# Moving GpSimd's long operations to other slots, and growing the lead earlier, in a fused attention and feed-forward kernel

### Which function is being tuned?

```python
Q = (x @ Wq.T).reshape(b, t, h, d)                 # t = 2048, h = 16, d = 8
latent_k, latent_v = x @ Wk_down.T, x @ Wv_down.T  # l = 64
q_lat = einsum('bthd,hdl->bthl', Q, q_to_latent)
logits = einsum('bthl,bsl->bhts', q_lat, latent_k) / sqrt(l)
attn = softmax(where(causal, logits, -1e30))
heads = einsum('bthl,hld->bthd', einsum('bhts,bsl->bhtl', attn, latent_v), v_up)
x = layernorm(x + heads.reshape(b, t, h * d) @ Wout.T)
x = layernorm(x + (fp8(x) @ fp8(weight).T + bias))
```

### Which lines change?

Chunk 1's lead goes from 20 to 24 slots, and in chunk 0 the lead grows from 16 by one slot in every four from slot 13 on. VectorE's third parts of chunk 1 move from slots 1 and 5 to slots 9 and 17, and their stores to slot 20. The function `quiet` returns the next slot of the unit that has neither a mask nor a split. The additions, scales, norms, rounding and the bias of a finished chunk are put in such slots; the bias is added in two halves, each in its own slot. The parts of chunks 2 and 3 get slots two after a unit's first.

```diff
-    LEAD = (16, 20, 28, 36)
+    LEAD = (16, 24, 28, 36)
+
+    def lead(g):
+        c = UNITS[UNIT_OF[g]][0]
+        return LEAD[c] if c else LEAD[0] + min(max(g - 13, 0) // 4, LEAD[1] - LEAD[0])
...
-        S_UP_TO[g] = min(NT, max(S_UP_TO[g - 1], min(g + 1 + LEAD[UNITS[UNIT_OF[g]][0]], S_UP_TO[g - 1] + 1 + g % 2)))
+        S_UP_TO[g] = min(NT, max(S_UP_TO[g - 1], min(g + 1 + lead(g), S_UP_TO[g - 1] + 1 + g % 2)))
...
-    SUBTRACT_AT = {1: 2, 5: 3}
-    PARTS_AT = {70: 4, 86: 5, 130: 6, 146: 7}
-
-    LAST_WEIGHTS_AT = F[3 * H + 8]
+    SUBTRACT_AT = {9: 2, 17: 3}
+
+    def quiet(g):
+        return next(s for s in range(g, NT) if s - F[UNIT_OF[s]] in range(2, SIZE[UNIT_OF[s]] - 3, 2))
+
+    PARTS_AT = {F[H] + 2: 4, F[H + 2] + 2: 5, F[2 * H + 1] + 2: 6, F[2 * H + 2] + 2: 7}
+    PART_STEPS_AT = {g + d: (n, k) for g, n in PARTS_AT.items() for k, d in enumerate((0, 2, 8, 10) if n < 6 else (0, 2, 4, 6))}
+
+    LAST_WEIGHTS_AT = F[3 * H + 8] + 2
...
-    ADD_X_AT = {g + 6: c for c, g in enumerate(AFTER)}
...
-    ADD_BIAS_AT = {g + 42: c for c, g in enumerate(AFTER)}
-    TURN_Y_AT = {g + 45 + 2 * a: 2 * c + a for c, g in enumerate(AFTER) for a in range(2)}
-    LINEAR_AT = {g + 49 + 2 * a: 2 * c + a for c, g in enumerate(AFTER) for a in range(2)}
-    ADD_F_AT = {g + 54: c for c, g in enumerate(AFTER)}
...
+    for c, g in enumerate(AFTER):
+        for add_at, stats_at, aggr_at, scales_at, norm_at in ((ADD_X_AT, STATS_AT, AGGR_AT, SCALES_AT, NORM_AT),
+                                                              (ADD_F_AT, STATS2_AT, AGGR2_AT, SCALES2_AT, NORM2_AT)):
+            g = quiet(g + 6)
+            add_at[g] = c
+            for t in range(BC):
+                stats_at[g + 5 + 5 * t] = aggr_at[g + 7 + 5 * t] = c, t
+            g = quiet(g + 25)
+            scales_at[g] = c
+            for t in range(BC):
+                g = quiet(g + 1)
+                norm_at[g] = c, t
+            if norm_at is NORM_AT:
+                g = quiet(g + 1)
+                ROUND_AT[g] = c
+                for a in range(2):
+                    TURN_Y_AT[g + 4 + 2 * a] = LINEAR_AT[g + 8 + 2 * a] = 2 * c + a
+                for a in range(2):
+                    g = quiet(g + 1)
+                    ADD_BIAS_AT[g] = c, a
+        STORE_AT[g + 4] = c
...
-                    for i in range(PARTS):
+                    for i in range(PARTS - 1):
                         store_part(2, i)
                         store_part(3, i)
+                if g == 20:
+                    store_part(2, PARTS - 1)
+                    store_part(3, PARTS - 1)
...
-                    pool.wait_ge(y_rounded, ADD_BIAS_AT[g] + 1)
-                    add_bias(ring(y, ADD_BIAS_AT[g]), y_biased, 0)
+                    c, a = ADD_BIAS_AT[g]
+                    pool.wait_ge(y_rounded, c + 1)
+                    add_bias(half_of(y, 2 * c + a), y_biased)
```

More of the change, by code:

```diff
@@ L140, in postln_block_kernel @@
-    ADD_BIAS_AT = {g + 42: c for c, g in enumerate(AFTER)}
-    TURN_Y_AT = {g + 45 + 2 * a: 2 * c + a for c, g in enumerate(AFTER) for a in range(2)}
-    LINEAR_AT = {g + 49 + 2 * a: 2 * c + a for c, g in enumerate(AFTER) for a in range(2)}
-    ADD_F_AT = {g + 54: c for c, g in enumerate(AFTER)}
-    STATS2_AT = {g + 60 + 5 * t: (c, t) for c, g in enumerate(AFTER) for t in range(BC)}
-    AGGR2_AT = {g + 62 + 5 * t: (c, t) for c, g in enumerate(AFTER) for t in range(BC)}
-    SCALES2_AT = {g + 80: c for c, g in enumerate(AFTER)}
@@ L147, in postln_block_kernel @@
-    NORM2_AT = {g + 81 + 2 * t: (c, t) for c, g in enumerate(AFTER) for t in range(BC)}
-    STORE_AT = {g + 90: c for c, g in enumerate(AFTER)}
+    ADD_X_AT, STATS_AT, AGGR_AT, SCALES_AT, NORM_AT, ROUND_AT, ADD_BIAS_AT = {}, {}, {}, {}, {}, {}, {}
+    TURN_Y_AT, LINEAR_AT, ADD_F_AT, STATS2_AT, AGGR2_AT, SCALES2_AT, NORM2_AT, STORE_AT = {}, {}, {}, {}, {}, {}, {}, {}
+    for c, g in enumerate(AFTER):
[19 more added lines that the diff above has]
+        STORE_AT[g + 4] = c
@@ L660, in round_y, with add_bias @@
                 pool.tensor_copy(ring(y8, c), ring(y, c), saturate=False).then_inc(y_rounded, 1)
-            def add_bias(of, done, n):
+            def add_bias(of, done):
                 for t in range(of.shape[1]):
@@ L667, in add_f @@
             def add_f(c):
-                pool.wait_ge(y_biased, c + 1)
+                pool.wait_ge(y_biased, 2 * (c + 1))
                 pool.wait_ge(ffn_rounded, 2 * (c + 1))
@@ L682, in _ @@
                         copy_values(u)
[L683 to L690, removed]
+                if g in PART_STEPS_AT:
+                    n, k = PART_STEPS_AT[g]
+                    if k == 0:
+                        first_of_whole(n)
+                    elif k == 1:
+                        rest_of_whole(n)
+                    elif k == 2:
+                        second_of_whole(n)
+                    else:
+                        third_of_whole(n)
                 if g in ADD_MORE_AT:
@@ L724, in _ @@
             pool.wait_ge(first_normed, 1)
-            add_bias(half(y, 0), y_biased, 0)
+            add_bias(half(y, 0), y_biased)
         @block.scalar
@@ L1322, in second_residual_half @@
                 else:
-                    dve.wait_ge(y_biased, HALVES + 1)
+                    dve.wait_ge(y_biased, 2 * HALVES + 1)
                 dve.wait_ge(ffn_rounded, 2 * HALVES + a + 1)
```

### Where does the old version spend its time?

How to read it: one execution, slowest core, us unless ns; L and a number is a source line. 1 busy time by engine, 2 the same in 40 slices (tenths; PEclk the granted TensorE clock), 3 DMA queues, 4 the chain that set the end, 5 groups by cost and what they waited for, 6 DMA issues and landing times.

```text
span 446.0 us, 24629 instructions
## 1 busy us (share of the span) xinstructions
PE 420.2 (94%) x10412; PEld 280.3 (63%) x10412; DVE 382.9 (86%) x917; ACT 380.1 (85%) x782; POOL 189.0 (42%) x529
## 2 busy tenths in 40 slices
PE   8799999998989999999999999999999999999990
PEld 4465556765657576666666676677666777767560
DVE  5698899897989989989899899989899999989027
ACT  4679989998989779898889898799999899999972
POOL 7666657668863331834521312125316321112212
PEclk9989999999999999999999999999999999999996
DMA  5554331312231200200302002000200100000000
GB/s 161 116 148 131 97 89 35 90 32 68 60 83 57 66 4 3 58 3 4 93 4 61 10 4 56 3 4 4 56 4 4 51 4 4 3 4 4 4 3 24
DMA packets 13228, 19.03 MB, mean 43 GB/s; under 512 B 2076, under 2 KB 9652, under 8 KB 13120
## 3 DMA queue, kind: packets, MB, share of 16 engines
q1 hardware_dynamic: 12296, 16.46, 13.8%
q0 software_dynamic: 416, 0.70, 0.8%
q10 hardware_dynamic: 408, 0.32, 0.3%
HBM read 11.65 MB, written 4.19 MB: 36 GB/s over the span
## 4 chain that ended last, share of the span: by engine, by line
PE 64%; DVE 17%; ACT 7%; issue 7%; POOL 4%; ACTq 0%; DVEq 0%; POOLq 0%
PE t_bank L943 21%; PE t_bank L950 19%; PE s_all L928 18%; DVE tile_max L1218 8%; ACT probs L793 6%; DVE masked_scores L1228 3%; PE t_bank L894 1%; ACT q_aug L807 1%; PE s_all L1107 1%; DVE tile_max L1228 1%; PE t_bank L1006 1%; POOL y L655 1%; PE t_bank L1026 1%; POOL sums L626 1%; PE t_bank L1015 1%
## 5 line engine op out<-in xcount | busy, mean ns | idle before, releaser
L793 ACT ACTIVATE probs<-t_bank 128x512 f32<-128x512 f32 (+3 forms) x640 | 314.9, 537 | 43.3 <-PE t_bank L943 29.1
L943 PE MATMUL t_bank<-q_aug,k_aug 99*32 99x512 bf16 (+3 forms) x2560 | 245.9, 350 | 3.1 <-ACT q_aug L807 0.9
L928 PE MATMUL s_all<-k_aug,q_aug 72*32 72x512 bf16 (+3 forms) x2560 | 239.2, 351 | 5.5 <-DVE tile_max L1218 3.8
L1218 DVE TENSOR_REDUCE tile_max<-s_all 128x2 f32<-128x1024 f32 x192 | 228.8, 1216 | 17.7 <-PE s_all L928 15.4
L950 PE MATMUL t_bank<-probs,v_head 128*32 128x128 f32 x4352 | 236.1, 272 | 3.5 <-POOL probs L598 2.7
L950 PEld LDWEIGHTS t_bank<-probs,v_head 128*32 128x32 f32 x4352 | 146.7, 110 | 61.6 <-POOL probs L598 4.7
L1228 DVE CUSTOM_DVE_ANT_0 masked_scores<-s_all,mask 128x128 bf16<-128x128 f32 (+3 forms) x256 | 113.6, 485 | 15.0 <-PE s_all L928 7.3
L928 PEld LDWEIGHTS s_all<-k_aug,q_aug 72*32 72x32 bf16 x2560 | 75.2, 96 | 42.5 <-DVE tile_max L1218 30.9
L943 PEld LDWEIGHTS t_bank<-q_aug,k_aug 99*32 99x32 bf16 x2560 | 76.3, 94 | 28.5 <-ACT probs L793 9.2
L578 POOL CAST max_parts<-neg_max 128x4 bf16<-128x4 f32 x63 | 12.1, 192 | 119.3 <-DVE neg_max L1234 118.9
L598 POOL TENSOR_SCALAR_AFFINE_SELECT probs<-probs 128x512 f32<-128x512 f32 x63 | 40.1, 636 | 46.3 <-ACT probs L793 29.5
(11 more groups left out here) (133 smaller groups left out, 207.4 us busy)
## 6 DMA issues: line engine op xcount, KB each, us to landing
q_aug<-q_parts_dram SPq DMA_DIRECT2D x14, 288.0 KB
k_aug<-k_parts_dram SPq DMA_DIRECT2D x42, 96.0 KB
k_aug<-k_aug SPq DMA_DIRECT2D x12, 108.0 KB
q_parts_dram<-q_parts SPq DMA_DIRECT2D x10, 128.0 KB, 2.5
k_parts_dram<-k_parts SPq DMA_DIRECT2D x9, 128.0 KB, 2.4
xT_sb<-in_xT SPq DMA_DIRECT2D x4, 256.0 KB, 3.4
x_sb<-in_x SPq DMA_DIRECT2D x16, 64.0 KB, 3.5
out<-z SPq DMA_DIRECT2D x3, 256.0 KB, 3.5
```

The costliest lines, as they stand in the source:

```text
L793: act.activation(probs[:, p + o:p + CW], used_bank(BANK_T[g])[:, o:CW], ACT.Exp).then_inc(t_exped, 1)
L928: mm = pe.matmul(s_bank[i % S_RING][m:m + COL, 0:w], q_aug[0:ROWS, u % Q_RING, r * BT + m:r * BT + m + COL], keys, start=True, stop=True)
L943: mm = pe.matmul(bank[m:m + COL, o:CW], k_aug[0:MAXED, j // BC, h, j % BC * BT + m:j % BC * BT + m + COL], q_aug[0:MAXED, u % Q_RING, o:CW ...
L1218: dve.tensor_reduce(tile_max[:, u % M_RING, r:r + 2, cc], scores, AX.X, ALU.max).then_inc(s_reduced, 1)
```

### What were the times without the change?

| what | value |
|---|---|
| median of 3 runs | 448.7 us (448.17 to 448.9) |
| profiled execution, its own time | 447.7 us |
| its span | 446.0 us |
| PE busy | 420.2 us (94%) |
| DVE busy | 382.9 us (86%) |
| ACT busy | 380.1 us (85%) |
| POOL busy | 189.0 us (42%) |
| mean granted clock of TensorE | 0.989 of full speed |

### What happened to the run time?

The edit hardly moved the run time (-0.39%).

The changed kernel takes 446.73 us, the median of 9 runs (446.54 to 447.72); the kernel before takes 448.64 us beside it. The ratio is 0.9961 with a 95% interval of 0.9947 to 0.9974, so the change makes the kernel 1.2 to 2.4 us faster. The profiled execution took 446.68 us, its span is 444.9 us.

A forecast was written before the change was run, and what follows sets the result against it. TensorE was taken to set the pace between 20 and 160 us, VectorE close behind. Terms -2.0 (placement) - 0.5 (lead) - 0.1 (third parts) + 0.5 (rows) = -2.1 us gave 446.6 us, range 444.2 to 449.6 us.

The forecast's parts named there:

- the placement: GpSimd's long work in slots without masks and splits, 20 to 160 us: 2 us less waiting by TensorE.
- the 3.4 us of TensorE's waits for GpSimd: TensorE's waits in 20 to 160 us: 2.7 us for masks, 0.7 us for split row maxima; 2 us taken as gain.
- the longer lead: Eight tiles of maxima spread over chunk 0, ahead of chunk 1: perhaps 0.5 us of TensorE's 2.2 us waits for VectorE goes.
- VectorE's free 2.8 us: Stretch ahead of chunk 1 where VectorE has 20.00 - 17.18 = 2.8 us free, to take the eight tiles.
- The third parts of chunk 1: Moving two third-part subtractions away from the first slots: a few tenths at the start, 0.1 us in the sum.
- The load of chunk 1's rows: First tile wanted some six slots earlier with the load issued at the same slot: 0.5 us more allowed.
- The slower outcome that was named: Chunk 1's rows land late, TensorE stands some 3 us more, little gained from GpSimd: 450.3 us; slower given 0.18.

### Why was the prediction right or wrong?

**The main cause is GpSimd's order.** The gain was expected from the placement: masks that no longer stand behind the norms and the bias of a finished chunk. Moving only that work took the kernel from 448.10 to 446.05 us (ratio 0.9949, interval 0.9929 to 0.9969) and left no wait of TensorE for a mask between 60 and 160 us, where there had been 2.7 us. Moving only the splitting of the later projections left 2.8 us of such waits and made the kernel 0.2% slower. With the bias in its old slot four additions began at 107.00 us and lasted 1.70 us, and the mask behind them began at 108.66 us. In its section on engine and sequencer instructions the page "PSUM — Partial Sum Buffer" of the Trainium skill says that the "ScalarE/VectorE/GpSimdE queues are strict FIFO". The trace agrees.

**Its size.** 2 us of the 3.4 us of TensorE's waits for GpSimd were counted as gain. All of GpSimd's long work moved, and nothing else of the change, measured 2.6 us (445.75 against 448.38). The slots of chunk 1 and the first of chunk 2, 64 to 208 of 640, became 2.06 us shorter with the same matmuls in them, and the slots behind them 0.59 us, the cause of which is open. That 2 us came out in chunk 1 is in part luck. The forecast took off a part because some masks are late through ScalarE and GpSimd stays as busy; in fact all 2.7 us of waits for masks went, and 0.6 us came back as waits for VectorE (2.2 to 2.8 us). The 3.4 us themselves were put together wrongly: 0.7 us of them, for split maxima, lie in the first 24 us of the kernel, where none of GpSimd's work was moved, and 0.6 us of them are still there.

**The step that failed is the longer lead.** Row maxima made up to eight slots earlier were to bring 0.5 us by using VectorE's free 2.8 us between 40 and 60 us; what they cost in chunk 0 was put at nothing. VectorE did take the tiles (17.18 to 18.68 us busy there), but TensorE's busy time in that window fell from 18.67 to 17.64 us. The room was counted wrongly: the eight tiles keep VectorE busy 3.63 us more in slots 0 to 64 (38.69 to 42.32 us), and the first of them come ahead of 40 us, where VectorE had no room (9.61 of 10 us busy from 28 to 38 us in the kernel before). With the placement made, adding the lead did take TensorE's waits for VectorE from 20 to 160 us from 2.8 to 2.3 us, as hoped. But it lengthened slots 0 to 64 by 1.79 us and shortened slots 64 to 208 by 1.46 us. Of the 1.79 us, 1.1 us is a stop that comes without the lead too (1.0 and 0.7 us in the two kernels with a part of the placement), so how much of it is the lead's is not shown. Another 0.6 us is a wait for a mask that had been on time: the lead had moved a split into that mask's slot and ahead of it, and GpSimd first stood 0.86 us for VectorE's maximum. The medians are 445.75 us without the lead and 446.30 us with it. Their intervals overlap (0.9926 to 0.9958 and 0.9938 to 0.9972), so a loss is not shown, but a gain on top of the placement is not there. Made without the placement, the longer lead and the later third parts of chunk 1 together did bring 0.9 us (447.45 against 448.38, ratio 0.9984): lead and placement shorten the same slots, and the forecast added them up.

**The third parts of chunk 1.** A few tenths were expected from taking two of VectorE's subtractions out of the first slots. With the placement and the old lead, slots 0 to 64 take 43.21 us with the later subtractions and 43.27 us without: nothing.

**The load of chunk 1's rows.** A loss of 0.5 us was allowed because the rows are wanted earlier, on the strength of a wait of 0.6 us for rows before. That wait is for rows of chunk 0 and ends at 19.84 us, ahead of any slot that the change moves; it is 0.6 us after the change as well. The slower outcome that was named, TensorE standing for rows some 3 us longer, did not come: no such wait for chunk 1's rows is in the trace.

**The sum.** -2.1 us was forecast and -1.9 us measured (448.64 to 446.73). The two agree because errors cancel: the placement alone gave 2.6 us and not 2.0, while lead and third parts, counted as -0.6, brought nothing on top of it and perhaps cost some tenths, and the allowance of 0.5 us for rows stood where no such loss occurred.

### What carries over to other kernels?

When a bottleneck engine waits for a short operation of an otherwise half-idle engine, look at what stands ahead of it in that engine's order; moving uncritical work behind the short one, here norms and 1.7 us of additions, gave 2.05 us of 448, more than the other two parts of the change. Check the new order of every such pair after any change of a lead: here a lead put a split back ahead of a mask, for 0.6 us. Do not add the gains of a placement and of a longer lead when both act on the same slots, and count the tiles of work on both sides of the cut before calling a stretch faster. Before a wait is priced as one that a change moves, see when it occurs: here two waits of 0.7 and 0.6 us lay in the first 22 us, ahead of all the work of GpSimd that was moved.

### What was not expected of the hardware?

In the middle of a tile of four matmuls, with nothing in the program to wait for, TensorE stood for 1.1 us in the changed kernel. It stood 1.4 us with the longer lead and the later third parts but GpSimd's work in its old slots, and 1.1 us with GpSimd's work moved and the longer lead. It also stood 1.0 us with only a finished chunk's work moved, and 0.7 us with only the splitting of the later projections moved. In the three kernels with the longer lead it falls between the second and the third matmul of a tile 256 wide; in the two others it falls within a group of value matmuls and ends at 48.4 and 48.2 us. The kernel before and the two kernels with all of GpSimd's work moved but the old lead show no such stop above 0.25 us there. In the changed kernel it comes while rows are being loaded. TensorE's busy time falls to 0.15 of 1 us in this window, with the DMA engines at a share of 0.47:

```profile
48.00:49.00 1.00, 0.15 (x6) 0.15 (x7) 0.93 (x5) 0.56 (x3) 0.81 (x3) 1.00 0.47 142
49.00:50.00 1.00, 1.00 (x32) 0.90 (x34) 0.61 (x3) 0.28 (x1) 0.81 (x4) 1.00 0.06 17
```

The traces point to TensorE's own instructions, which came late. The stop falls at the same place in the order of TensorE's instructions in all five kernels, after the 837th or 838th recorded matmul, whatever that matmul belongs to. At this place two of the three other kernels pause too, for 0.24 us (the kernel before) and 0.23 us. And in all eight traces TensorE goes on there 1.3 to 1.5 us after the end of a packet of 16,384 bytes on the instruction queue q8. In the changed kernel this packet is under way from 46.34 to 47.50 us, beside the packets of the loads on q1, and TensorE goes on at 48.85 us. The DMA queues of the changed kernel from 46.3 to 47.5 us (packets, MB, share):

```profile
q1 hardware_dynamic: 121, 0.20, 72.6%
q8 instruction: 1, 0.02, 6.0%
```

No run was made on it, so the cause is not shown; that the loads delay the packet is a guess. The stop is as large as the differences between the best of these kernels, so a single profile can't rank them by their slots 0 to 64. Two kernels with the old lead have it, so it is not the longer lead alone that brings it about.
